# A new order of each engine's work and of the PSUM buffers in a fused convolution-attention and expert layer

### What is the reference?

```python
x = x + _L0_conv_ref(_ln_c(x), ...)
    # theta, phi, g_xs = relu(bn(W x));  Gs = theta^T phi;  Gs_joint = relu(bn(ggs_w [Gs^T; Gs]))
    # x = sigmoid(bn(ws2 relu(bn(ws1 [mean g_xs; Gs_joint])))) * x          (spatial gate)
    # theta_c, phi_c, g_xc = relu(bn(W x^T)); Gc = theta_c phi_c; Gc_joint = relu(bn(ggc_w [Gc^T; Gc]))
    # return sigmoid(bn(wc2 relu(bn(wc1 [mean g_xc; Gc_joint])))) * x       (channel gate)
t = _to_tokens(x)
t = t + _L0_ffn_ref(_ln_t(t), ...)
    # router_probs = softmax(x @ router_w + router_b); top 2, renormalised
    # expert_out = einsum("bnd,edc->bnec", x, expert_w) + expert_b; weighted sum of the two taken
x = _from_tokens(t, x)
```

### What was edited?

The change permutes the calls of one step on all engines and the places of the uses in `USES`; no operation is added or taken out, and no size changes. On TensorE the runs of strip operations fall otherwise: `joint(1, 0)` follows `joint(0, 1)`, `hidden_c` follows one `low_half` later, `hidden(0)`, `channel_logit` and `joint(1, 1)` follow that, `hidden(1)` and `finish(0)` move into the next step, `x2_tokens(0)` and `x2_tokens(1)` move into the step before. Counted in the list of one step, TensorE's strip operations stand in nine groups before and in eight after. The hunks of `USES`, of ScalarE (in part), of TensorE and of VectorE (in part):

```diff
@@ -33,50 +33,50 @@
 
 
 USES = (
+    ("x2_tok2", 4, "stats2_ready", 3),
+    ("hid1", 3, "hid_ready", 2),
+    ("x2_tok3", 4, "stats2_ready", 4),
     ("slogit", 3, "slogit_copied", 1),
-    ("x2_tok0", 4, "stats2_ready", 1),
-    ("x2_tok1", 4, "stats2_ready", 2),
-    ("x2_tok2", 4, "stats2_ready", 3),
-    ("x2_tok3", 4, "stats2_ready", 4),
     ("sturn", 3, "slogit_read", 1),
     ("tp0", 2, "tp_ready", 1),
+    ("tp1", 2, "tp_ready", 2),
     ("gx", 2, "gx_ready", 2),
-    ("tp1", 2, "tp_ready", 2),
     ("tp_tok0", 2, "tp_tok_ready", 1),
+    ("tp_tok1", 2, "tp_tok_ready", 2),
+    ("shift_row", 4, "shift_row_ready", 1),
+    ("fin0", 5, "out_ready", 1),
     ("x_tok00", 1, "xt_ready", 1),
-    ("tp_tok1", 2, "tp_tok_ready", 2),
     ("x_tok01", 1, "xt_ready", 2),
+    ("fin1", 5, "out_ready", 2),
     ("x_tok10", 1, "xt_ready", 3),
     ("x_tok11", 1, "xt_ready", 4),
-    ("shift_row", 4, "shift_row_ready", 1),
     ("mix", 2, "mix_ready", 1),
     ("chan0", 3, "chan_ready", 1),
-    ("fin1", 5, "out_ready", 2),
     ("joint000", 2, "joint_ready", 1),
     ("joint100", 2, "joint_ready", 2),
+    ("chan1", 3, "chan_ready", 2),
+    ("logit", 4, "logit_ready", 1),
+    ("rstd_row", 1, "rstd_row_ready", 1),
     ("fin2", 5, "out_ready", 3),
-    ("chan1", 3, "chan_ready", 2),
-    ("rstd_row", 1, "rstd_row_ready", 1),
-    ("logit", 4, "logit_ready", 1),
+    ("chan2", 3, "chan_ready", 3),
+    ("rlogit", 4, "rlogit_read", 1),
     ("gram", 3, "gram_ready", 2),
-    ("rlogit", 4, "rlogit_read", 1),
     ("fin3", 5, "out_ready", 4),
-    ("chan2", 3, "chan_ready", 3),
     ("jc", 3, "jc_ready", 1),
     ("joint001", 2, "joint_ready", 3),
     ("joint101", 2, "joint_ready", 4),
+    ("joint010", 2, "joint_ready", 5),
+    ("joint110", 2, "joint_ready", 6),
     ("hc", 3, "clogit_read", 1),
     ("hid0", 2, "hid_ready", 1),
-    ("joint010", 2, "joint_ready", 5),
-    ("joint110", 2, "joint_ready", 6),
-    ("x1_ch00", 3, "x2_ready", 1),
     ("joint011", 2, "joint_ready", 7),
     ("joint111", 2, "joint_ready", 8),
+    ("x1_ch00", 3, "x2_ready", 1),
     ("x1_ch01", 3, "x2_ready", 2),
     ("x1_ch10", 3, "x2_ready", 3),
-    ("hid1", 2, "hid_ready", 2),
     ("x1_ch11", 3, "x2_ready", 4),
-    ("fin0", 4, "out_ready", 1),
+    ("x2_tok0", 3, "stats2_ready", 1),
+    ("x2_tok1", 3, "stats2_ready", 2),
...
@@ -818,38 +818,40 @@
                     rstd_copy(1)
                     return
 
+                gate_low(6, 5)
+                hidden(1, 3)
+                gate_low(7, 5)
                 space_copy(3)
-                gate_low(7, 5)
+                gate_low(8, 5)
+                gate_low(9, 5)
                 theta_phi(0, 2)
                 space_exp(3)
+                theta_phi(1, 2)
...
+                logit_copy(4)
                 rstd_copy(1)
-                logit_copy(4)
+                channels(2, 3)
                 gram_copy(0, 3)
                 gram_copy(1, 3)
                 router_exp(4)
-                channels(2, 3)
                 joint_c(3)
                 joint(0, 1, 0, 2)
                 joint(0, 1, 1, 2)
+                joint(1, 0, 0, 2)
+                joint(1, 0, 1, 2)
+                gate_low(0, 4)
                 hidden_c(3)
-                gate_low(0, 4)
                 gate_low(1, 4)
                 hidden(0, 2)
-                joint(1, 0, 0, 2)
-                joint(1, 0, 1, 2)
+                joint(1, 1, 0, 2)
+                joint(1, 1, 1, 2)
                 gate_low(2, 4)
                 channel_exp(3)
                 gate_low(3, 4)
-                joint(1, 1, 0, 2)
-                joint(1, 1, 1, 2)
                 gate_low(4, 4)
                 gate_low(5, 4)
-                hidden(1, 2)
-                gate_low(6, 4)
 
             step(act, 0, 1, ahead=True)
             space_weights()
...
-                space_logit(3)
-                x2_tokens(0, 4)
-                x2_tokens(1, 4)
                 x2_tokens(2, 4)
+                low_half(6, 5)
+                hidden(1, 3)
                 x2_tokens(3, 4)
                 low_half(7, 5)
+                space_logit(3)
+                high_half(6, 5)
+                low_half(8, 5)
                 space_turn(3)
+                high_half(7, 5)
+                low_half(9, 5)
                 theta_phi(0, 2)
-                gx(2)
+                theta_phi(1, 2)
                 if 2 * k + p == 2:
                     wide_weights(0)
-                theta_phi(1, 2)
+                gx(2)
                 if 2 * k + p == 2:
                     wide_weights(1)
                 tp_tokens(0, 2)
                 if 2 * k + p == 2:
                     wide_weights(2)
-                x_tokens(0, 0, 1)
-                high_half(6, 5)
-                high_half(7, 5)
-                low_half(8, 5)
-                low_half(9, 5)
+                high_half(8, 5)
+                high_half(9, 5)
                 tp_tokens(1, 2)
                 if 2 * k + p == 2:
                     wide_weights(3)
+                shift_turn(4)
+                low_half(10, 5)
+                low_half(11, 5)
+                high_half(10, 5)
+                finish(0, 5)
+                x_tokens(0, 0, 1)
                 x_tokens(0, 1, 1)
+                finish(1, 5)
+                high_half(11, 5)
                 x_tokens(1, 0, 1)
+                low_half(12, 5)
                 x_tokens(1, 1, 1)
-                high_half(8, 5)
-                low_half(10, 5)
-                shift_turn(4)
                 mixed(2)
                 if 2 * k + p == 2:
                     wide_weights(4)
                     late_weights()
-                high_half(9, 5)
-                high_half(10, 5)
                 if 2 * k + p == 3:
                     expert_weights()
                 channels0_high(3)
-                finish(1, 5)
-                low_half(11, 5)
-                low_half(12, 5)
+                high_half(12, 5)
                 channels0_low(3)
-                high_half(11, 5)
-                high_half(12, 5)
                 joint(0, 0, 2)
+                channels(1, 3)
+                logits(4)
+                rstd_turn(1)
                 finish(2, 5)
-                channels(1, 3)
-                rstd_turn(1)
-                logits(4)
-                low_half(0, 4)
+                channels(2, 3)
+                router(4)
                 gram_first(3)
-                router(4)
-                low_half(1, 4)
+                high_half(1, 4)
+                high_half(2, 4)
                 gram_turn(3)
                 finish(3, 5)
-                channels(2, 3)
+                low_half(0, 4)
                 joint_c(3)
                 joint(0, 1, 2)
+                joint(1, 0, 2)
+                low_half(1, 4)
                 hidden_c(3)
-                high_half(1, 4)
-                high_half(2, 4)
+                hidden(0, 2)
                 channel_logit(3)
-                hidden(0, 2)
-                joint(1, 0, 2)
+                joint(1, 1, 2)
                 low_half(2, 4)
                 low_half(3, 4)
                 high_half(3, 4)
                 x1_channels(0, 0, 3)
-                joint(1, 1, 2)
                 x1_channels(0, 1, 3)
                 low_half(4, 4)
+                x1_channels(1, 0, 3)
+                high_half(4, 4)
+                x1_channels(1, 1, 3)
                 low_half(5, 4)
-                high_half(4, 4)
                 high_half(5, 4)
-                x1_channels(1, 0, 3)
-                hidden(1, 2)
-                low_half(6, 4)
-                x1_channels(1, 1, 3)
-                finish(0, 4)
+                x2_tokens(0, 3)
+                x2_tokens(1, 3)
 
             step(pe, 0, 1, ahead=True)
             space_weights()
...
-                finish(0, 5)
                 stats2(0, 4)
                 stats2(1, 4)
                 stats2(2, 4)
+                gate_high(4, 5)
                 stats2(3, 4)
+                gate_high(5, 5)
+                moments2(4)
                 space_logit(3)
-                moments2(4)
+                gate_high(6, 5)
+                gate_high(7, 5)
                 space_gain(3)
-                gate_high(6, 5)
+                gate_high(8, 5)
                 x1_tokens(0, 3)
+                gate_high(9, 5)
+                finish(0, 5)
                 x1_tokens(1, 3)
                 if 2 * k + p == 3:
                     expert_weights()
-                gate_high(7, 5)
-                gate_high(8, 5)
+                gate_high(10, 5)
+                finish(1, 5)
                 stats1(0, 1)
                 stats1(1, 1)
-                gate_high(9, 5)
-                gate_high(10, 5)
-                finish(1, 5)
                 moments1(1)
                 mix_low(2)
                 if 2 * k + p == 2:
...
-                gate_high(4, 4)
-                gate_high(5, 4)
                 residual(1, 0, 3)
                 if 2 * k + p == 1:
```

(44 more changed lines are left out.)

### What did one profiled run look like?

One profiled execution on the slowest core, in us unless ns is written; L12 is line 12 of the kernel. 1 busy time (PEld: TensorE's weight loads), 2 busy tenths in 40 slices (PEclk: granted clock), 3 DMA queues, 4 the chain that ended last, 5 costly groups with the idle time before them and its releaser, 6 DMA issues.

```text
span 1810.6 us, 38963 instructions
## 1 busy us (share of the span) xinstructions
PE 1733.6 (96%) x13140; PEld 1288.1 (71%) x13140; DVE 1445.2 (80%) x4704; ACT 1207.2 (67%) x3346; POOL 1131.2 (62%) x1268
## 2 busy tenths in 40 slices
PE   4789999999999999999999999999999999999996
PEld 3357777777777777777777777777777777777774
DVE  4457888888888888888888888888888888887666
ACT  4446676777667677766767766766766676777554
POOL 1224676766667676667676666767666676766565
PEclk9799999999999999999999999999999999999998
DMA  4112221112222112222211222221122221122111
GB/s 137 36 58 69 90 90 68 63 69 90 73 90 82 64 64 81 81 82 90 73 64 67 87 72 90 90 73 64 64 90 73 91 86 61 63 80 73 37 54 54
DMA packets 56179, 135.15 MB, mean 75 GB/s; under 512 B 16268, under 2 KB 18333, under 8 KB 55982
## 3 DMA queue, kind: packets, MB, share of 16 engines
q1 hardware_dynamic: 55320, 130.81, 20.9%
q10 hardware_dynamic: 662, 1.84, 0.3%
HBM read 106.50 MB, written 26.13 MB: 73 GB/s over the span
## 4 chain that ended last, share of the span: by engine, by line
PE 85%; DVE 10%; ACT 2%; issue 1%; DMA 1%; POOL 1%; SPq 0%; POOLq 0%; DVEq 0%; ACTq 0%
PE high L1246 5%; PE rot L1057 5%; PE low L1246 5%; PE rot L1101 5%; PE rot L1102 5%; PE rot L1111 5%; PE high L1248 5%; PE high L1247 5%; PE low L1248 4%; PE low L1247 4%; PE rot L1037 4%; PE rot L1070 3%; PE rot L1004 3%; PE rot L1200 3%; PE rot L971 3%; PE rot L1071 2%
## 5 line engine op out<-in xcount | busy, mean ns | idle before, releaser
L809 ACT ACTIVATE part<-low,gv 128x128 f32<-128x128 f32 (+1 forms) x1664 | 475.2, 376 | 167.2 <-PE low L1248 91.1
L570 POOL TENSOR_TENSOR part<-part 128x256 f32<-128x256 f32 (+1 forms) x416 | 326.4, 785 | 324.7 <-DVE part L1693 319.0
L1693 DVE SCALAR_TENSOR_TENSOR part<-high,gv,part 128x128 f32<-128x128 f32 x1536 | 424.7, 341 | 79.2 <-ACT part L809 47.7
L575 POOL TENSOR_TENSOR otok<-part 128x128 f32<-128x128 f32 (+1 forms) x416 | 268.2, 645 | 32.6
L1101 PE MATMUL rot<-x1h,wch 128*128 128x256 f32 x960 | 236.0, 285 | 0.0
L1102 PE MATMUL rot<-x1h,wcl 128*128 128x256 f32 x960 | 230.2, 279 | 0.0
L535 POOL TENSOR_TENSOR tp_l<-tp,tp_h 128x448 fp32r<-128x448 f32 x64 | 65.7, 1026 | 238.6 <-ACT tp_h L686 238.5
L1101 PEld LDWEIGHTS rot<-x1h,wch 128*128 128x128 f32 x960 | 181.5, 189 | 2.5 <-issue 1.1
L1102 PEld LDWEIGHTS rot<-x1h,wcl 128*128 128x128 f32 x960 | 181.7, 189 | 1.3
L1246 PE MATMUL low<-weh,xh 128*128 128x512 f32 x384 | 170.6, 444 | 8.9 <-DVE part L1693 8.6
L703 ACT ACTIVATE j<-rot,bggs 128x448 f32<-128x448 f32 (+3 forms) x256 | 136.1, 582 | 60.4 <-PE rot L1057 57.5
(11 more groups left out here) (246 smaller groups left out, 3927.0 us busy)
## 6 DMA issues: line engine op xcount, KB each, us to landing
xin<-in_x SPq DMA_DIRECT2D x32, 784.0 KB, 4.3
x<-in_x SPq DMA_DIRECT2D x32, 784.0 KB, 4.3
cen<-shift_rows SPq DMA_DIRECT2D x32, 784.0 KB, 4.0
out<-x SPq DMA_DIRECT2D x64, 392.0 KB, 2.4
y_ch<-rstd_rows SPq DMA_DIRECT2D x32, 768.0 KB, 3.8
otok<-in_ggs_w SPq DMA_DIRECT2D x1, 600.2 KB
tok<-in_ggs_w SPq DMA_DIRECT2D x1, 600.2 KB
rstd_rows<-both_rows SPq DMA_DIRECT2D x32, 7.0 KB
```

Of the source, the lines that this page charges most:

```text
L570: nc.gpsimd.tensor_tensor(part[0:n, slot, 0:2, :], part[0:n, slot, 0:2, :], part[0:n, slot, 2:4, :], ALU.add).then_inc(sem("half_sum"), 1)
L575: nc.gpsimd.tensor_tensor(otok[0:n, t, :], part[0:n, slot, 0, :], part[0:n, slot, 1, :], ALU.add).then_inc(sem("token_ready"), 1)
L809: last = nc.scalar.activation(part[0:n, turn % RING, e, :], src, ACT.Copy, scale=gv[par(p, back)][0:n, t, e:e + 1])
L1693: last = nc.vector.scalar_tensor_tensor(out=own, in0=src, scalar=gv[par(p, back)][0:n, t, HALF + e:HALF + e + 1], in1=own, op0=ALU.mult, o ...
```

### How fast was the old version?

| | |
|---|---|
| median time of three runs | 1809.95 us (1807.14 to 1812.34) |
| the profiled execution's own time | 1812.42 us |
| span of its trace | 1810.6 us |
| granted TensorE clock, mean | 0.986 of full speed |
| PE busy (matmul) | 1733.6 us, 96% of the span |
| DVE busy | 1445.2 us, 80% |
| ACT busy | 1207.2 us, 67% |
| POOL busy | 1131.2 us, 62% |

### What was expected?

TensorE, busy 1733.6 of 1810.6 us, was taken to set the time. About 6 us from fewer strip groups and 9 us from the joint product's wait made 15 us; with a third taken back, 1800 us was expected, range 1784 to 1816.

### What happened to the run time?

The kernel now needs 1.3% less time.

The changed kernel takes 1785.78 us (median of four, 1785.14 to 1788.80) against 1809.86 us before it (four, 1807.14 to 1812.34), 24.1 us less; the ratio is 0.9871 with an interval of 0.9853 to 0.9889. The profiled execution took 1785.14 us.

A forecast was written before the change was run, and what follows sets the result against it.

The forecast's parts named there:

- TensorE sets the time, and only its waits and changes of form can move it: TensorE, busy 1733.6 of 1810.6 us, bounds the kernel; the change acts only through what lies between its instructions.
- The wait of the joint product is worth 0.29 us per pair: TensorE's joint product waits for a buffer VectorE's last `finish` must read: 4.3 us in 15 pairs, 9 us in all.
- The new rotation takes the wait away: The joint product's buffer now comes from the Gram product, read earlier, so most of its 9 us wait should go.
- A group of strips costs 0.19 us, and there is one less: On TensorE, entering and leaving strips costs about 0.19 us; nine groups per pair become eight, saving about 6 us.
- All 32 pairs gain and nothing is lost at the ends: Savings per pair on TensorE were counted over all 32 pairs: about 6 us and 9 us, together 15 us.
- A third taken back for new waits: A third of the 15 us gain was deducted because a denser order puts new waits somewhere, giving 1800 us.
- the rival: ScalarE comes late by one tile, 1.14 us, every pair and TensorE waits: 36 us lost, about 1831 us; slower had 0.20.

### Where the prediction was right and where it was wrong

**The main cause.** The kernel went from 1809.9 to 1785.8 us mostly because TensorE no longer waits for VectorE's router. The router was late because GpSimd's splits ran beside it: two of the router's instructions with two SBUF inputs took 1.09 and 0.97 us instead of 0.27 us, until a split had ended. With two of the splits put behind two sums in the old kernel, and nothing else, it took 1789.3 us instead of 1811.7 (pairs 52.52 instead of 53.19 us apart). That is a ratio of 0.9875, and the whole change has 0.9871. With one split done twice in the changed kernel, 1.0 us more per pair on an engine that is 60% busy, it took 1806.9 instead of 1785.8 us. In the change it is VectorE's list that shortens the overlap: its centring now stands ahead of two expert gates and falls on another GpSimd instruction. GpSimd's old order put back alone left 1786.5 us; with the gates ahead of the centring again besides, it was 1819.6 us. The old place of the gates with GpSimd's new order was not run.

**TensorE sets the time, and only its waits and changes of form can move it: right in the middle of the run.** Its busy time fell by 27.3 us with the same instructions, and no run changed the time by more than 2 us without a change of the distance of pairs on TensorE. At the ends other things count, as told below.

**The wait of the joint product is worth 0.29 us per pair: the step that failed most.** That was the idle time in the list of waits, 9 us over the run. The price is 0.68 us: pairs were 53.19 us apart with it and 52.52 us once the splits were moved, 18 us over the 27 distances in the middle. Two products on 64 rows each run side by side; while one waits, the other still counts as busy, so the profile shows only the rest. In the pair at 1002 us the second product started 0.74 us behind the first, and the list shows 0.32 us. From the first start to the successor's start the operation took 1.44 us with the wait and 0.75 us without, and this could be read before the change was tried.

**The new rotation takes the wait away: wrong.** The prediction had the joint product take its buffer from the Gram product instead of from VectorE's `finish`. With the old order of these two buffers put back the changed kernel took 1785.6 us, and TensorE had no wait in the middle. What took the wait away is the earlier `finish`, 3.04 us behind the router's start instead of 4.07. With the router made late again by a split done twice, the rotation moved the wait from the joint product to others and the time stayed (1806.9 us with the new rotation, 1808.5 us with the old one).

**A group of strips costs 0.19 us, and there is one less: half of the price.** One group more in the changed kernel cost 0.37 us per pair and took the kernel from 1785.8 to 1797.6 us. The 0.19 us were read on the whole-array products at both ends alone; the strips lose about as much again. From the kernel with the splits moved to the changed one a pair loses another 0.56 us. By the run with one group more the group less would be some 0.37 us of that. The two `theta_phi` put side by side, without `gx` between, give 0.15 us (the three together go from 2.50 to 2.35 us), which the prediction didn't count. Neither was taken back alone, and places of transposes among the products changed too, so this split is an estimate.

**All 32 pairs gain and nothing is lost at the ends: wrong.** The prediction multiplied both its prices by 32. The 27 distances in the middle gain 33.4 us, but the run-out, from the 29th pair's `shift_row` to the end, grew from 194.5 to 200.6 us. TensorE's waits in it after the change have two that were not there before, for a read of `finish` and for ScalarE's `hc`:

```profile
PE rot L1101 <- DVE x L1703: 2.8, 1, 2.8
PE rot L1187 <- ACT hc L772: 2.3, 1, 2.3
```

They are 5.1 us, but other waits shrank: all of TensorE's waits in the run-out make 20.0 us before and 22.7 us after. Its busy time there went from 170.7 to 174.1 us; `shift_row` stands at another place in the step, and 1181 matmuls follow it instead of 1163. What lengthens the run-out stays open, as no run tried it. It goes with the new order: it was 200.6 to 203.7 us in all seven kernels that have it and 190.9 to 194.5 us in the three with the old one. Against the old kernel with two splits moved, the forms are worth 15.2 us in the middle, but the ends are 12.5 us longer (9.7 in the run-out, 2.8 on the way to the second pair, which differed by up to 7 us between these ten traces). So the two spans differ by 2.7 us.

**A third taken back for new waits: wrong, as was the rival.** The forecast was a gain of 10 us, 15 less the third; the measured one is 24.1. In the middle no new wait came; that the run-out lost 6.1 us, about the 5 taken back, is luck. The rival, ScalarE late by one tile in every pair and 1831 us, did not happen: with `hidden(1)` and the copy of the logits among ScalarE's gates TensorE's list shows no wait for it in the middle. A late engine did bring the kernel to 1819.6 us, with the gates ahead of the centring and GpSimd's old order, but it was VectorE with its router.

### What carries over to other kernels?

Price a wait on TensorE from the start of the waiting operation to the start of its successor, against an instance that didn't wait; the idle column hides what a neighbour's overlap covers. When an instruction takes 1.0 us in one place and 0.27 us in another at the same size, look at what GpSimd or VectorE, whichever is the other, does while it lasts and where it ends: moving two instructions of an engine with over a third of its time free was worth 22 us here, nearly as much as a new order of everything. Price a change of form on the strips as well as on the products beside them (0.37 us here and not 0.19), and take the ends of a pipeline out of a sum that is per pair.

### What did the runs show that was not expected?

VectorE and GpSimd hold each other up both ways, and neither shows as a wait: two of the router's instructions on VectorE stood at 1.09 and 0.97 us instead of 0.27 under GpSimd's splits, and a sum on GpSimd at 3.08 us instead of 0.46 under VectorE's centring. Both count as busy time. GpSimd's busy time fell from 1131.2 to 1066.4 us without any work taken from it.

One microsecond of extra work per pair on GpSimd, at 60% busy, cost 0.69 us per pair on TensorE, about 21 us over the run.
